# A graph layer's edge pass: the gathers of GpSimd tied to the weights that TensorE forms

**Trace summary.** How to read it: one execution, slowest core, us unless ns; L and a number is a source line. 1 busy time by engine, 2 the same in 40 slices (tenths; PEclk the granted TensorE clock), 3 DMA queues, 4 the chain that set the end, 5 groups by cost and what they waited for, 6 DMA issues and landing times.

```text
span 574.8 us, 16769 instructions
## 1 busy us (share of the span) xinstructions
PE 513.4 (89%) x5900; PEld 444.2 (77%) x5900; DVE 344.7 (60%) x1126; ACT 185.4 (32%) x357; POOL 405.3 (71%) x434
## 2 busy tenths in 40 slices
PE   6857999879997999988998998899978799999886
PEld 6825888768886888876877886788767688887776
DVE  6725555556476646586565657565756656557763
ACT  3743213233233313243242233231433223133421
POOL 2257777777777777777777777777777777777770
PEclk9977555865598555598585569655887855557985
DMA  9932222222222222222222222322322222222220
GB/s 240 343 91 72 76 67 75 67 77 70 74 81 75 67 77 80 64 75 81 75 67 76 75 68 75 81 76 63 80 76 71 72 75 80 64 81 71 76 69 23
DMA packets 38783, 48.10 MB, mean 84 GB/s; under 512 B 9908, under 2 KB 31443, under 8 KB 38379
## 3 DMA queue, kind: packets, MB, share of 16 engines
q0 software_dynamic: 20160, 34.33, 22.3%
q1 hardware_dynamic: 18193, 13.46, 7.9%
q10 hardware_dynamic: 410, 0.07, 0.1%
HBM read 40.67 MB, written 4.00 MB: 78 GB/s over the span
## 4 chain that ended last, share of the span: by engine, by line
POOL 61%; issue 20%; PE 10%; DVE 1%; DMA 1%; DVEq 0%; POOLq 0%; ACT 0%
POOL gath L463 61%; PE ps L701 3%; PE ps L691 2%; PE ps L696 1%; PE ps L682 1%; DMA gath<-table,src_sb 1%; PE ps L733 1%; PE ps L726 0%; PE ps L697 0%; DVE P L555 0%; DVE agg L592 0%; PE ps L731 0%; PE ps L727 0%; DVEq L577 0%; DVE res L617 0%
## 5 line engine op out<-in xcount | busy, mean ns | idle before, releaser
L463 POOL DMA_INDIRECT gath<-table,src_sb x416 | 396.7, 954 | 128.7 <-issue 128.4
L701 PE MATMUL ps<-S,P 128*64 128x32 f32 x2496 | 238.6, 267 | 0.0
L701 PEld LDWEIGHTS ps<-S,P 128*64 128x64 f32 x2496 | 225.6, 190 | 0.0
L696 PE MATMUL ps<-S,P 128*64 128x48 f32 x832 | 158.4, 288 | 43.9 <-DVE agg L592 43.4
L696 PEld LDWEIGHTS ps<-S,P 128*64 128x64 f32 x832 | 107.1, 181 | 82.8 <-DVE agg L592 62.9
L550 DVE TENSOR_TENSOR P<-ps,gath 128x512 f32<-128x512 f32 x103 | 71.1, 690 | 140.0 <-DMA gath<-table,src_sb 76.0
L691 PE MATMUL ps<-fc_sb,hid 64*128 64x192 f32 x832 | 138.8, 471 | 0.1
L697 PE MATMUL ps<-S,P 128*64 128x16 f32 x832 | 131.7, 238 | 0.0
L496 ACT ACTIVATE hid<-ps,fb_sb 128x256 f32<-128x256 f32 x104 | 49.2, 473 | 221.8 <-PE ps L682 221.3
L697 PEld LDWEIGHTS ps<-S,P 128*64 128x64 f32 x832 | 116.5, 192 | 0.0
L691 PEld LDWEIGHTS ps<-fc_sb,hid 64*128 64x128 f32 x832 | 95.6, 262 | 18.6 <-issue 13.1
(11 more groups left out here) (90 smaller groups left out, 250.2 us busy)
## 6 DMA issues: line engine op xcount, KB each, us to landing
gath<-table,src_sb POOLq DMA_INDIRECT x416, 3.1
agg<-zeros SPq DMA_DIRECT2D x3, 1024.0 KB, 12.8
emb<-emb_t SPq DMA_DIRECT2D x104, 24.0 KB
out<-res SPq DMA_DIRECT2D x24, 78.1 KB
x_sb<-x SPq DMA_DIRECT2D x5, 350.0 KB
table<-prod SPq DMA_DIRECT2D x3, 420.0 KB
sh_sb<-sh_t SPq DMA_DIRECT2D x1, 840.0 KB, 8.1
table<-prod SPq DMA_DIRECT2D x1, 280.0 KB
```

The lines of the kernel that those rows point to most:

```text
L463: nc.gpsimd.indirect_dma_start(gath[:, u, j, :], None, table, bass.IndirectOffsetOnAxis(ap=src_sb[:, t:t + 1], axis=0)).then_inc(landed, 16)
L696: nc.tensor.matmul(oj[0:64, :, 0:3], pj[:, 64:128], sj[:, :, 1:4], start=True, stop=True)
L701: ins = nc.tensor.matmul(oj[64:128, :, c:4:3 - c], pj[:, lo:lo + 64], sj[:, :, 0:2 + c:1 + c], start=(c == 0), stop=(c == NC - 1), skip_gr ...
```

**Timings so far.**

| what | value |
|---|---|
| time, median of 3 runs | 581.4 us (577.6 to 588.2) |
| the profiled execution: own time, span | 576.47 us, 574.8 us |
| busy: PE, PEld, DVE, ACT, POOL | 89%, 77%, 60%, 32%, 71% |
| chain that ended last, by engine | POOL 61%, issue 20%, PE 10% |
| mean granted TensorE clock | 0.684 |
| L463, gathers: starts | first 37.0, last 559.2 us, 416 of them |
| waits: DVE L550 for the gather | 76.0 us, 46 times |
| waits: DVE L550 for the weights (PE L691) | 64.0 us, 44 times |

**Computes.**

```python
s, v = h[:, :64], h[:, 64:].reshape(n, 32, 3)
xs, xv = s @ W1_s / 8, einsum('nmc,mk->nkc', v, W1_v) / sqrt(32)
w = silu(edge_embed @ fc_w1 + fc_b1) @ fc_w2 + fc_b2      # 192 per edge
xs_e, xv_e = xs[src], xv[src]                              # the gather
m0_a = w_ss * xs_e * sh0
m1_a = (w_sv * xs_e)[:, :, None] * sh1[:, None, :]
m1_b = w_vs[:, :, None] * xv_e * sh0
m0_b = w_vv * einsum('emc,ec->em', xv_e, sh1) / sqrt(3)
agg = segment_sum(concat([m0_a, m0_b, m1_a, m1_b]), dst) / sqrt(avg_deg)
out = agg @ W2 / sqrt(96) + h @ Wsc                        # per kind
return x + concat([silu(out_s[:, :64]), out_v * silu(out_s[:, 64:])])
```

**Change tried.** Before it issues the gathers of group q, GpSimd also waits until TensorE has counted q finished weight groups in `p_w`, that is, until the weights of group q-1 are formed. Nothing else differs.

```diff
                         u = q % SLOTS
                         if q >= SLOTS:
                             pool.wait_ge(p_prod, q - SLOTS + 1)
+
+                        if q >= 1:
+                            pool.wait_ge(p_w, q)
                         for j in range(QT):
                             t = q * QT + j
                             landed = p_gath[u] if q < NQ - 1 else p_last[j]
```

**Effect.** Slower: a run takes 12.3% more time than it did.

| | before | after |
|---|---|---|
| median | 579.93 us (573.44 to 589.65, 10 runs) | 651.24 us (642.91 to 657.48, 10 runs) |
| ratio | | 1.123, 95% interval 1.117 to 1.130 |
| profiled execution: time, span | 576.47, 574.8 us | 650.58, 648.9 us |
| mean granted clock of TensorE | 0.684 | 0.568 |

The account below looks back on a forecast made before the run. The prediction took GpSimd's gathers to pace the edge pass, with TensorE slower at its low clock. Low sets at 2.5 us each gave 36 us, up to 58; it added 37 us to the time before: 618 us, between 594 and 642.

Parts of the forecast that it names:

- GpSimd paces the pass, so a wait of its gathers is added to the end: Edge pass: GpSimd's 416 gathers, 396.7 us busy plus 128.7 us issue, set the pace; any unmet new wait lengthens the kernel.
- At the high clock the wait is met: Gathers at TensorE's high clock: weights of the group in front end 1.98 us before the next group's first gather.
- Of the 23 sets with a node tile 14 or 15 are low now, which gives 36 us: Edge pass: 14 or 15 of 23 four-group sets at TensorE's low clock cost 36 us, up to 58 if more become low.
- 2.5 us for each low set: Four groups at TensorE's low clock: TensorE needs 22.7 us against GpSimd's 20.2, and each such set loses 2.5 us.
- The strongest way to not slower, small added waits that leave the clock high: TensorE's small waits keep its clock high, the new wait is nearly always met, time stays 583 us; within 2% had chance 0.12.

**Why the prediction was wrong.**

Slower was forecast, for the right reason, but 618 us (594 to 642) against 651 measured: 37 us of loss where there were 71. In what follows a step is TensorE's work on one group of four tiles; a set is four steps, with 16 gathers and mostly one node tile; a low set or step runs at TensorE's low clock level; stored groups are those whose gathers GpSimd has issued in advance.

**The main cause.** At TensorE's low clock (1.2 GHz) four steps with a node tile take it 23.2 us, and GpSimd's 16 gathers take 20.0 us. Without the wait GpSimd runs ahead through such stretches, and TensorE works off the stored groups at the high clock. With the wait GpSimd stands still for 3.2 us in each low set, and nothing is stored to recover it: 45 waits for the weights are worth 69 us of the 74.1 by which the span grew. That the price hangs on TensorE's pace and not on the wait as such is shown by two extra matmuls of 448 columns in each step, which kept the granted clock at 0.976 and TensorE's own four steps at 19.4 us: with the wait the kernel took 583.7 us, without it 576.7. The 71 us became 7.

**GpSimd paces the pass, so a wait of its gathers is added to the end: right.** After the last gather the kernel needed 15.6 us before and 15.3 us after.

**At the high clock the wait is met: right.** With the two extra matmuls, at a clock of 0.976, GpSimd's waits for the weights are worth 4.8 us in place of 69.

**"Of the 23 sets with a node tile 14 or 15 are low now, which gives 36 us": this step failed.** It took the number of low sets from the mean clock of the kernel before. The prediction itself said that with nothing stored TensorE would wait sooner after each rise, and more sets might be low, up to 58 us, and then added 37 us. By the mean clock the low share of the time rose from 63% to 86%; of the 23 node-tile steps in the loop, 20 ran wholly at the low level after and 10 before (told by the hidden layer's 0.80 or 0.49 us and the step's length). The traces show how the high stretches were cut short: before, a rise at 406 us was followed by five steps that begin at the high level, until the stored groups were used up and TensorE waited 2.31 us; after, a rise at 355 us was followed by a wait of 3.46 us in the same step. Over the last 92 steps the nine high stretches of two to eight steps became seven of one or two. The low stretches also grew, from 1 to 11 steps to 9 to 19, and why rises became rarer stays open: in most low sets after the change TensorE waits 0.3 to 0.6 us in one step of four, which it seldom did before, but no run tried whether that is the reason.

**"2.5 us for each low set": also too small, at 3.2 us.** GpSimd's own pace is 20.0 us, not the 20.2 of the overall mean, and the set takes 23.2, not 22.7: with gathers that start behind the weights, the products come so late that in one step of the four TensorE waits about 0.4 us more for VectorE's sums. The 69 us of waits are worth 21.5 sets at 3.2 us; 21.5 at the 2.5 us of the prediction would have been 54. So of the 33 us between its 36 and the 69, the number of low sets makes 18 and their price 15. Either error alone would have left the time inside the range, at about 635 or 628 us; both together took it out.

**The strongest way to not slower, small added waits that leave the clock high: it went the other way.** The waits that ended the high stretches were 1.7 to 3.5 us long and stood in the first or second step behind each rise, and the clock fell. In sum TensorE waited no more for VectorE's sums than before (38.2 us against 43.4), so here the sum of its waits doesn't tell the clock.

The size of the store counts: with the wait one group looser the kernel took 594.1 us, clock 0.651, so about three quarters of the loss were gone. With the wait kept and the node tile cut on TensorE to one matmul, a low set took 21.6 us and the kernel 619.2 us at a clock of 0.562: less work for TensorE, and more of it, both made the wait cheaper, because both brought its steps nearer to GpSimd's pace or under it.

**What to carry to other kernels.**

Where an engine changes its pace during a kernel, a producer that runs ahead is what evens it out: before tying the producer to the consumer, compare the two not at the mean pace but at the slow one, and price each slow stretch with the full difference. And ask what the consumer does when its fast stretch begins: if it finds nothing stored and waits, and waiting is what ends its fast stretch, the number of slow stretches isn't the old one.

**What the runs showed of the hardware.**

TensorE stayed at the low level while it hardly idled. The kernel after the change, 200 to 350 us (us; busy us of PE, PEld, DVE, ACT, POOL; granted clock, DMA share, GB/s):

```profile
200.00:350.00 150.00, 146.33 (x1425) 126.85 (x1424) 79.21 (x249) 40.19 (x77) 97.32 (x103) 0.51 0.24 65
```

PE was busy for 146.33 of 150 us at a granted clock of 0.51, and the 19 steps from 244.73 to 350.44 us all begin at the low level; with the same wait and two more matmuls of 448 columns in each step it was busy for 144.29 us at 0.99. The Trainium skill, page "TensorE: Matmul & The Clock Gate", section "What's actually happening", says that the throttled state is the default and that activity releases it. The second stretch agrees; the first shows TensorE busy and still throttled, and where the two differ the measurement decides. Which property of the extra matmuls made the difference wasn't tried.

Holding the clock high did not make the kernel before faster: 576.73 us with two extra matmuls, ratio 0.999 (0.995 to 1.002), since GpSimd's gathers pace it at either level: from the first to the last they took 523.5 us there and 522.2 us without the extra matmuls.
